# Attention loop of a four-layer kernel: the queries' second form built by on-chip transfers, and the tile's work put in another order

## What was changed

QT no longer repeats the high half, and the groups for QB are gone: four groups of eight transposes make QA and KA. QB is written by four transfers a tile from SBUF to SBUF, on the queue of SyncE, each of 64 partitions by 8 heads, which put QA's lower partitions into QB's upper ones and the reverse; the scores wait for all four. TensorE's order becomes: two groups for QA, output projection of the tile before, two groups for KA, update product of the state, first scores, query times state, later scores, projections. VectorE and ScalarE are put in an order to match.

```diff
-        QT = r.take([HEADS, 192], F16)
+        QT = r.take([HEADS, P], F16)
...
+                def swap(t):
+                    for h0, ready in ((0, evac_act), (8, evac_dve)):
+                        sp.wait_ge(ready, t * 2 + 1)
+                        for p in (0, 64):
+                            sp.dma_start(QB[p:p + 64, h0:h0 + 8, :], QA[64 - p:128 - p, h0:h0 + 8, :]).then_inc(swapped, 16)
+
+                swap(0)
+                with sp.Fori(1, NT) as t:
+                    swap(t)
...
-            def attention(t, first, last):
-
-                for g in range(6):
-                    which, h0 = g % 3, 8 * (g // 3)
-                    if g == 0:
-                        pe.wait_ge(q_split, t + 1)
-                    if g == 2:
-                        pe.wait_ge(k_split, t + 1)
-                    if g % 2 == 0:
-                        pe.wait_ge(evac_act, t * 3 + g // 2)
-                    else:
-                        pe.wait_ge(evac_dve, t * 3 + g // 2)
-                    d = bank[2 + g % 2][:, :].bitcast(F16)
-                    for h in range(8):
-                        src = (QT[:, h0 + h, 0:P], QT[:, h0 + h, 64:192], KTk[:, h0 + h, :])[which]
-                        mm = pe.transpose(d[:, h * P:(h + 1) * P], src, ident16[:, :])
-                    mm.then_inc(trans_ready, 1)
-
-                for g in range(4):
-                    if g == 0:
-                        pe.wait_ge(evac_act, t * 3 + 2)
-                        pe.wait_ge(evac_dve, t * 3 + 1)
-                        pe.wait_ge(r_ready, t)
-
-                    if g == 2:
-                        pe.wait_ge(evac_act, t * 3 + 3)
-                        pe.wait_ge(evac_dve, t * 3 + 3)
-                    if g >= 2:
-                        pe.wait_ge(s_decayed, t * 4 + g - 1)
-                    for h in range(4 * g, 4 * g + 4):
-                        d = bank[4 + g % 2][:, (h % 4) * P:(h % 4 + 1) * P]
-                        pe.matmul(d, KA[:, h, :], QA[:, h, :], start=True, stop=False)
-                        mm = pe.matmul(d, KA[:, h, :], QB[:, h, :], start=False, stop=True)
-                    mm.then_inc(s_ready, 1)
-
+            def transposed(t, g):
+                h0, src = 8 * (g % 2), (QT, KTk)[g // 2]
+                if g == 0:
+                    pe.wait_ge(q_split, t + 1)
+                if g == 2:
+                    pe.wait_ge(k_split, t + 1)
+                if g % 2 == 0:
+                    pe.wait_ge(evac_act, t * 2 + g // 2)
+                else:
+                    pe.wait_ge(evac_dve, t * 2 + g // 2)
+                d = bank[2 + g % 2][:, :].bitcast(F16)
+                for h in range(8):
+                    mm = pe.transpose(d[:, h * P:(h + 1) * P], src[:, h0 + h, :], ident16[:, :])
+                mm.then_inc(trans_ready, 1)
+
+            def scores(t, g):
+                if g == 0:
+                    pe.wait_ge(evac_act, t * 2 + 2)
+                    pe.wait_ge(swapped, t * 64 + 64)
+                    pe.wait_ge(r_ready, t)
+                if g == 2:
+                    pe.wait_ge(evac_dve, t * 2 + 2)
+                if g >= 2:
+                    pe.wait_ge(s_decayed, t * 4 + g - 1)
+                for h in range(4 * g, 4 * g + 4):
+                    d = bank[4 + g % 2][:, (h % 4) * P:(h % 4 + 1) * P]
+                    pe.matmul(d, KA[:, h, :], QA[:, h, :], start=True, stop=False)
+                    mm = pe.matmul(d, KA[:, h, :], QB[:, h, :], start=False, stop=True)
+                mm.then_inc(s_ready, 1)
...
+            def from_state(t):
                 pe.wait_ge(state_lo, t + 1)
                 pe.wait_ge(o_ready, t)
+                pe.wait_ge(evac_dve, t * 2 + 1)
...
+            def to_state(t):
                 pe.wait_ge(k_mul, t + 1)
...
-                if not last:
-                    proj(t + 1, 0, bank[0], q_ready)
-                if not first:
-                    pe.wait_ge(s_decayed, t * 4 + 4)
-                    xt_transposes(pe, t - 1, t - 1, hlA, bank[5])
-                if not last:
-                    pe.wait_ge(state_ready, t + 1)
-                    proj(t + 1, 1, bank[1], k_ready)
+
+            def from_chunk(t):
                 pe.wait_ge(s_decayed, t * 4 + 4)
                 for h in range(HEADS):
                     c, q = h // 4, 32 * (h % 4)
                     mm = pe.matmul(bank[7][q:q + 32, c * P:(c + 1) * P], V[:, h * HD:(h + 1) * HD], Sd[:, h, :],
                                    start=True, stop=True)
                 mm.then_inc(pv_ready, 1)
+
+            def out_proj(t):
+                pe.wait_ge(o_lo, t + 1)
+                o = (oH, oL)
+                three(bank[4][:, :], lambda a, k: o[a][:, k, :], lambda b, k: Wproj[:, b, k, :]).then_inc(y_ready, 1)
+
+            def attention(t, first, last):
+                transposed(t, 0)
+                transposed(t, 1)
+                if not first:
+                    out_proj(t - 1)
+                transposed(t, 2)
+                transposed(t, 3)
+                to_state(t)
+                scores(t, 0)
+                scores(t, 1)
+                from_state(t)
+                scores(t, 2)
+                scores(t, 3)
+                if not last:
+                    proj(t + 1, 0, bank[0], q_ready)
+                    pe.wait_ge(state_ready, t + 1)
+                    proj(t + 1, 1, bank[1], k_ready)
+                if not first:
+                    pe.wait_ge(s_decayed, t * 4 + 4)
+                    xt_transposes(pe, t - 1, t - 1, hlA, bank[5])
+                from_chunk(t)
                 if not last:
                     pe.wait_ge(q_mul, t + 2)
                     proj(t + 1, 2, bank[0], v_proj)
-                pe.wait_ge(o_lo, t + 1)
-                o = (oH, oL)
-                three(bank[4][:, :], lambda a, k: o[a][:, k, :], lambda b, k: Wproj[:, b, k, :]).then_inc(y_ready, 1)
...
+            out_proj(NT - 1)
...
+            def evacuate(t, g):
+                dve.wait_ge(trans_ready, t * 4 + g + 1)
+                h0, dst = 8 * (g % 2), (QA, KA)[g // 2]
+                dve.tensor_copy(dst[:, h0:h0 + 8, :].rearrange("p a b -> p (a b)"),
+                                bank[3][:, :].bitcast(F16)).then_inc(evac_dve, 1)
+
+            def decay(t, g):
+                dve.wait_ge(s_ready, t * 4 + g + 1)
+                i = dve.tensor_tensor(Sd[:, 4 * g:4 * g + 4, :].rearrange("p a b -> p (a b)"), bank[4 + g % 2][:, :],
+                                      decT[:, 4 * g:4 * g + 4, :].rearrange("p a b -> p (a b)"), ALU.mult)
+                i.then_inc(s_decayed, 1)
+
+            def residual_a(t):
+                dve.wait_ge(y_ready, t + 1)
+                dve.scalar_tensor_tensor(resA, bank[4][:, :], 1 / WS, tile(t), ALU.mult, ALU.add).then_inc(r_ready, 1)
+
+            def norm_a(t):
+                dve.wait_ge(r_ready, t + 1)
+                ln_stats(resA, 0)
+
+            st = state.rearrange("p h d -> p (h d)")
+            ot = oT.rearrange("p a b -> p (a b)")
+
             def attention(t, first, last):
-                for g in (1, 3, 5):
-                    dve.wait_ge(trans_ready, t * 6 + g + 1)
-                    h0 = 8 * (g // 3)
-                    dst = (QA, QB, KA)[g % 3]
-                    dve.tensor_copy(dst[:, h0:h0 + 8, :].rearrange("p a b -> p (a b)"),
-                                    bank[3][:, :].bitcast(F16)).then_inc(evac_dve, 1)
+                evacuate(t, 1)
                 if not first:
-                    ln_apply(t - 1, tile(t - 1), resA, 0)
-                for g in range(4):
-                    dve.wait_ge(s_ready, t * 4 + g + 1)
-                    i = dve.tensor_tensor(Sd[:, 4 * g:4 * g + 4, :].rearrange("p a b -> p (a b)"), bank[4 + g % 2][:, :],
-                                          decT[:, 4 * g:4 * g + 4, :].rearrange("p a b -> p (a b)"), ALU.mult)
-                    i.then_inc(s_decayed, 1)
-
+                    residual_a(t - 1)
+                evacuate(t, 3)
+                if not first:
+                    norm_a(t - 1)
                 kp = keep[:, bass.ds(t, 1)]
                 own.did(dve.scalar_tensor_tensor(state, state, kp, decS.unsqueeze(2).to_broadcast([P, HEADS, HD]), ALU.mult, ALU.mult))
                 own.settle()
                 dve.wait_ge(kv_ready, t + 1)
-                st = state.rearrange("p h d -> p (h d)")
                 dve.scalar_tensor_tensor(st, bank[1][:, :], kp, st, ALU.mult, ALU.add).then_inc(state_ready, 1)
+                decay(t, 0)
+                decay(t, 1)
+                if not first:
+                    ln_apply(t - 1, tile(t - 1), resA, 0)
+                decay(t, 2)
+                decay(t, 3)
                 dve.wait_ge(state_hi, t + 1)
                 dve.tensor_tensor(stateL, st, stateH, ALU.subtract).then_inc(state_lo, 1)
+                dve.wait_ge(inter_ready, t + 1)
+                own.did(dve.tensor_tensor(ot, bank[6][:, :], qdec.rearrange("p a b -> p (a b)"), ALU.mult))
```

(39 more changed lines are left out.)

## What the kernel has to compute

```python
def _lrpe(x, theta, offset=0):
    th = theta * index
    return jnp.concatenate([x * jnp.cos(th), x * jnp.sin(th)], axis=-1)
...
def step(state, inp):
    qi, ki, vi = inp
    scores = jnp.einsum('bhid,bhjd->bhij', qi, ki) * diag_decay
    o = jnp.einsum('bhij,bhjv->bhiv', scores, vi) + jnp.einsum('bhid,bhdv->bhiv', qi * q_decay, state)
    state = block_decay * state + jnp.einsum('bhjd,bhjv->bhdv', ki * k_decay, vi)
    return (state, o)
...
x = _layernorm(x + _L0_attn_ref(x, L0_attn_w_qkv, L0_attn_w_proj, L0_attn_theta), axis=-1)
```

## Where the time went without the edit

| | us |
|---|---|
| median of 3 executions | 1809.09 |
| lowest, highest | 1806.64, 1809.96 |
| profiled execution, its own time | 1813.25 |
| its span in the profile | 1811.4 |
| start of the first tile's transposes | 82.5 |
| end of the last tile's output projection | 466.5 |

### Profiler output for the unedited kernel

One profiled execution on the slowest core, in us unless ns is written; L12 is line 12 of the kernel. 1 busy time (PEld: TensorE's weight loads), 2 busy tenths in 40 slices (PEclk: granted clock), 3 DMA queues, 4 the chain that ended last, 5 costly groups with the idle time before them and its releaser, 6 DMA issues.

```text
span 1811.4 us, 34481 instructions
## 1 busy us (share of the span) xinstructions
PE 1504.7 (83%) x11701; PEld 847.7 (47%) x11702; DVE 991.8 (55%) x1938; ACT 750.3 (41%) x1323; POOL 740.9 (41%) x671
## 2 busy tenths in 40 slices
PE   1288888888599999999999736998888999999990
PEld 0155555554244444444455422655555556565650
DVE  5756665665567666755358966433333334444436
ACT  4233343344454545454345532433333344444440
POOL 0133332333300101013445444556555676666654
PEclk9699999999799999999999857999999999999995
DMA  8100000000297767674110115789999997878868
GB/s 315 70 1 0 0 0 0 0 0 1 96 321 258 254 230 256 231 257 170 47 47 12 42 45 167 202 236 255 254 257 244 214 170 142 145 140 144 141 111 287
DMA packets 90521, 261.06 MB, mean 144 GB/s; under 512 B 14080, under 2 KB 14496, under 8 KB 85728
## 3 DMA queue, kind: packets, MB, share of 16 engines
q1 hardware_dynamic: 54848, 174.36, 28.0%
q0 software_dynamic: 35616, 85.99, 24.2%
HBM read 158.84 MB, written 101.47 MB: 144 GB/s over the span
## 4 chain that ended last, share of the span: by engine, by line
PE 58%; DVE 16%; DMA 13%; issue 5%; POOL 3%; ACT 3%; DVEq 0%; SPq 0%; ACTq 0%; POOLq 0%
PE bank L480 13%; PE bank L769 11%; DMA acc<-X,WA 10%; PE bank L790 6%; PE bank L586 6%; PE bank L609 6%; PE bank L592 5%; PE bank L760 3%; PE bank L546 2%; DVE ARENA L939 2%; PE bank L512 1%; PE bank L469 1%; ACT ARENA L1226 1%; DMA ARENA<-acc 1%; DVE ARENA L911 1%
## 5 line engine op out<-in xcount | busy, mean ns | idle before, releaser
L769 PE MATMUL bank<-ARENA,XT 128*128 x1908 | 367.2, 330 | 1.8 <-DVE XT L1188 1.8
L1587 POOL DMA_INDIRECT acc<-X,WA x159 | 252.6, 1588 | 189.1 <-ACT X L1226 144.6
L769 PEld LDWEIGHTS bank<-ARENA,XT 128*128 128x128 f16 x1908 | 181.7, 99 | 125.4 <-issue 11.1
L790 PE MATMUL bank<-ARENA,XT 128*128 x795 | 201.2, 384 | 25.8 <-issue 14.6
L1188 DVE COPY XT<-bank 128x1024 f16<-128x1024 f16 x159 | 109.8, 691 | 191.5 <-PE bank L760 153.7
L1226 ACT ACTIVATE ARENA<-ARENA 128x512 f16<-128x512 f32 (+1 forms) x144 | 109.3, 770 | 227.2 <-DVE ARENA L974 130.6
L480 PE MATMUL bank<-WA,XT 128*128 128x512 f16 (+1 forms) x768 | 141.4, 335 | 71.3 <-DVE WA L829 35.4
L1581 POOL DMA_INDIRECT XT<-x_rows,WA x159 | 157.2, 989 | 56.6 <-issue 35.6
L480 PE MATMUL bank<-XT,STG 128*128 128x512 f16 x640 | 149.7, 381 | 0.0
L1226 ACT ACTIVATE XT<-bank 128x384 f16<-128x384 f16 (+2 forms) x207 | 126.3, 610 | 51.9 <-PE bank L469 50.0
L1226 ACT ACTIVATE X<-bank 128x512 f32<-128x512 f32 x159 | 93.6, 589 | 120.8 <-DMA acc<-X,WA 94.0
(11 more groups left out here) (214 smaller groups left out, 2487.5 us busy)
## 6 DMA issues: line engine op xcount, KB each, us to landing
WA<-w_exp SPq DMA_DIRECT2D x64, 640.0 KB, 5.2
w_scratch<-WA SPq DMA_DIRECT2D x64, 640.0 KB, 3.9
ARENA<-w_scratch SPq DMA_DIRECT2D x32, 1280.0 KB
acc<-ARENA SPq DMA_DIRECT2D x18, 256.0 KB, 3.1
x_rows<-ARENA SPq DMA_DIRECT2D x17, 256.0 KB, 2.1
STG<-xT SPq DMA_DIRECT2D x8, 512.0 KB, 6.4
X<-x SPq DMA_DIRECT2D x1, 4096.0 KB, 16.2
ARENA<-wc SPq DMA_DIRECT2D x8, 512.0 KB, 6.1
```

The source lines that it names most:

```text
L769: mm = pe.matmul(d, xTb[k.u % 2][:, a * KD + kd, :], weights(sl, b, kd * 2 * DFF, 2 * DFF), start=(a, b, kd) == (0, 0, 0), stop=(a, b, kd) ...
L790: mm = pe.matmul(d, hT[k.u % 2][:, c, :], weights(sl, j, c0, DIM), start=n == 0, stop=n == 4)
L1587: pool.indirect_dma_start(acc[i % 2], bass.IndirectOffsetOnAxis(blkidx[:, i:i + 1], 0), yD[i % 4], None, compute_op=ALU.add).then_inc(y_ou ...
```

## On the chip

New time over old: 0.9557, so faster.

| | us |
|---|---|
| kernel before, median (first chip) | 1808.3 |
| kernel after, median (same chip) | 1728.12 |
| ratio | 0.9557, 95% interval 0.9538 to 0.9576 |
| the same pair again on a later chip | 1809.42 and 1731.71, ratio 0.9588 (0.9557 to 0.9618) |

The change gains 80.2 us.

The account below looks back on a forecast made before the run. The prediction took each tile as a round of dependences through TensorE with holes; savings of 2.7 and 1.6 us less 0.5 us net 3.8 us a tile, 15 times 57 us, giving 1752 us, range 1733 to 1790.

Parts of the forecast that it names:

- The transposes, 2.7 us a tile: In each tile's block of transposes: six groups taking 4.77 us become four at about 2.1 us, saving 2.7 us.
- The wait ahead of the output projection, 1.6 us: TensorE's 1.7 us wait for the attention output's low half: value projection and two transpose groups cover it, saving 1.6 us.
- The wait in the scores: TensorE's 0.9 us wait inside the scores: grows by some 0.5 us, as VectorE updates the state before the first decay.
- the weak step: Four transfers moving 512 KB between eviction and first score: last lands near 6 us, TensorE filled until about 6.5 us.
- The forecast's way to be slower: On-chip transfers take over 8 us, each tile waits some 5 us, kernel about 1825 us; chance of slower 0.07.
- Fifteen times a tile: In the loop of sixteen tiles: the net saving of 3.8 us a tile counts 15 times, 57 us.

## Looking back

### Why the forecast was right in direction and too small

The kernel before took about 1809 us, the kernel after takes 1728; 1752 was forecast.

**Main cause.** The new order of the tile's work keeps TensorE busy through its waits on the other engines: in a tile of the kernel before TensorE was without work for 4.10 us of 24.28, in the kernel after for 0.41 of 19.07. With the new order and the queries' second form (QB, the low half over the high) still made by transposes, the kernel took 1748.8 us, 60 us less than the kernel before on the same chip, a tile 20.46 us instead of 24.28. The exchange by transfers adds the other 20 us, and only in that order (19.07 us a tile); put into the old order by itself it made the kernel 26 us slower, 1835.0 us. The two parts are thus not a sum of two gains (−60 and +26 would be −34; measured −80).

**The transposes, 2.7 us a tile: right.** It was forecast that six groups of transposes with their waits, 4.77 us, become four groups at about 2.1 us with the evictions hidden behind the output projection. (Of the waits in the 4.77 us the forecast named 0.8 us, for VectorE's evictions; 0.7 us more was for one of ScalarE's.) Measured, the two pairs take 1.06 and 0.99 us, 2.05 together, so 2.72 us saved.

**The wait ahead of the output projection, 1.6 us: right.** The value projection and two groups of transposes stand between the chunk product and the output projection. The wait fell from 1.7 to 0.18 us; from the start of the value projection to that of the output projection, without the transposes, it is 1.68 us less. The starts are 220.23 and 224.69 before, 213.41 and 217.25 after, less 1.06 us of transposes. With the projection put back into its own tile the wait was 1.1 us and the kernel took 1773.0 us, 41 to 45 us above the kernel after.

**The wait in the scores: this step failed.** TensorE's third group of scores needs the bank that VectorE's first decay empties. This wait was forecast to grow by 0.5 us a tile, since VectorE now updates the state (0.75 us) ahead of the first decay; no working was given for the 0.5. The stretch with the scores and the product of query and state took 3.72 us before (207.78 to 211.50, where the state's update began) and takes 2.92 after (203.76 to 206.68): it shrank by 0.80. The term is off by 1.3 us a tile, 19.5 us over fifteen tiles, of the 23.9 us by which the whole forecast was off. The stretch in the kernel before (L911 eviction, L840 norm, L917 decays, L528 scores, L546 state's update on TensorE), and the start of the value projection used above:

```profile
207.98 0.69 DVE L911 COPY ARENA<-bank 128x1024 f16<-128x1024 f16 x1 [0.71 <-PE bank L512]
...
208.58 0.54 DVE L840 TENSOR_SCALAR X<-ARENA,mv,rstd 128x512 f32 x1
...
209.04 2.69 DVE L917 TENSOR_TENSOR ARENA<-bank,ARENA 128x512 f32<-128x512 f32 x4
...
209.78 0.23 PE L528 MATMUL bank<-ARENA 128*128 128x128 f16 x1 [0.95 <-DVE ARENA L917]
...
211.50 2.06 PE L546 MATMUL bank<-ARENA 128*64 128x32 f32 x64
...
220.23 2.76 PE L480 MATMUL bank<-WA,XT 128*128 128x512 f16 x12
```

The forecast named the one thing that moved ahead of the decay and overlooked two that the same diff shows:

- TensorE's product of query and state (0.57 us) moved in between the second and third groups of scores, just where TensorE waits for the decay. With it put behind the scores again, a tile took 0.68 us more (19.75) and the wait 0.8 us instead of 0.2.
- VectorE's application of the norm (0.54 us) moved from ahead of the first decay to behind the second. With it put ahead again, a tile took 0.46 us more (19.53).

In the trace before, VectorE is busy with an eviction until 208.67, then applies the norm, and takes up the decay at 209.04, while the first group of scores had ended by 208.4. In the kernel after the first decay starts 1.13 us behind the first score (204.89 less 203.76) where it was 1.26 (209.04 less 207.78): VectorE comes no later, though it now updates the state first. The eviction is a third thing that moved out: VectorE's last one now ends at 202.56, before the first score, since TensorE's update of the state (2.0 us) stands between the last transposes and the scores. What this alone is worth was not tried. The two losses measured one at a time come to 1.14 us, more than the 0.80 that the stretch won; the difference has the sign of the state's update on VectorE, which does stand ahead now, as the forecast said. Whether the two losses add was not tried either.

**The transfers, called the weak step: they fit.** 6 us into the tile was forecast for the last landing and 6.5 for the first score. They are issued from 1.7 us after the first transpose (217.75 less 216.01), the last lands at about 5.8 us (2.3 us from issue to landing for 128 KB), and the first score stands at 6.8 us (222.83 less 216.01): 1 us spare. The Trainium skill (DMA: Bandwidth & Descriptors, section Anatomy of one DMA — SWDGE (gpsimd) path) puts the fixed part of a transfer that GpSimd issues at about 2.0 us. The transfers here went by SyncE's queue and took 2.2 to 2.3 us, so they are near that figure; no run here varies their size, so how much of it is fixed is not shown. The forecast took its bound from a 256 KB store to memory that lands in 3.1 us, which was long enough on the safe side. The forecast's way to be slower, transfers that TensorE has to wait for, did occur in the old order: there TensorE waited 2.3 us a tile for them.

**Fifteen times a tile.** 5.21 us x 15 is 78.2, the loop gained 77.1, the kernel 80.2 and 77.7 us on two chips. Multiplying one tile by fifteen was sound. In the profiles the time behind the attention is 1344.1 us before and 1339.1 and 1337.8 after; kernels with parts of the change have 1333.3 to 1339.1 there with the same program, so a gain of some us in later stages is neither shown nor excluded.

### What to carry to other kernels

When a diff reorders several in-order engines, list for every wait both sides: all that now stands ahead of the producer and all that now stands in the consumer's gap, moved out as well as moved in. A forecast that counts only what moved in can get the sign of the term wrong, as here. A transfer that replaces compute pays only where other work covers its landing time; look for that cover first, as the same exchange gained 20 us with it and cost 26 us without.

### What the runs showed of the hardware that was not expected

- A wait costs more than its length when TensorE's clock falls after it. With the exchange in the old order TensorE idled for 2.3 us (with holes of 0.7 and 0.6 us among the transposes shortly ahead), ran on at a granted clock of 1.00 for 1.35 us, and was then granted 0.51, 1.2 GHz, for 2.85 us; there the matmuls of the scores followed each other at 0.106 us, against 0.056 at the full clock. In the tile before and the tile after that one the clock was down already when the wait ended (0.50 from 191 to 193 us and from 242 to 244). A tile's mean granted clock was 0.93 against 1.00 in the kernels before and after, although the kernel before has an idle stretch of 1.7 us in each tile. By the Trainium skill (TensorE: Matmul & The Clock Gate, Part 1), it is activity that releases the throttle; the trace agrees in so far as the lower level follows the longest hole.
- The same subtraction on VectorE (128x512, both inputs in SBUF) took 2.19 us in the loop after, with GpSimd busy beside it throughout, 0.87 us with the new order alone, where GpSimd's operation was about to end as it began (GpSimd's next one then took 2.58 us instead of 2.13), and 0.69 us with GpSimd idle (last tile of the kernel after). VectorE's operations with one input from PSUM kept their 0.68 to 0.69 us. The Trainium skill (GPSIMD Engine Reference, section 1, Specifications) names contention between the two for VectorE operations "with two SBUF inputs"; the trace agrees. It lies on TensorE's way to the output projection and is a likely part of why 0.18 us of wait is left there: with 0.87 us there was none.

The subtraction in the loop of the kernel after, and in its last tile:

```profile
215.00 2.19 DVE L985 TENSOR_TENSOR ARENA<-ARENA 128x512 f16<-128x512 f32 x1 [0.70 <-ACT ARENA L1270]
...
383.29 0.69 DVE L985 TENSOR_TENSOR ARENA<-ARENA 128x512 f16<-128x512 f32 x1 [0.70 <-ACT ARENA L1270]
```

And with the new order alone:

```profile
203.87 0.87 DVE L979 TENSOR_TENSOR ARENA<-ARENA 128x512 f16<-128x512 f32 x1 [0.70 <-ACT ARENA L1264]
```
